# Eighteen products of a constant tile on TensorE ahead of the first QK pair

**Profile.** One profiled execution on the slowest core, in us unless ns is written; L12 is line 12 of the kernel. 1 busy time (PEld: TensorE's weight loads), 2 busy tenths in 40 slices (PEclk: granted clock), 3 DMA queues, 4 the chain that ended last, 5 costly groups with the idle time before them and its releaser, 6 DMA issues.

```text
span 344.2 us, 7066 instructions; the slowest of 8 cores (341.1 to 344.2 us)
## 1 busy us (share of the span) xinstructions
PE 317.3 (92%) x2928; PEld 177.8 (52%) x2928; DVE 251.0 (73%) x399; ACT 217.1 (63%) x281; POOL 207.3 (60%) x113
## 2 busy tenths in 40 slices
PE   0179999999999999999999999999899999999993
PEld 0124444444456666666666677654455545455451
DVE  2689576759557677777676779704789977998896
ACT  1180567757689999999999988803565431412174
POOL 2069944998969999999999998800141000203145
PEclk9999999999999999999999999999999999999999
DMA  7999381200004040404030110000000000000014
GB/s 166 295 343 345 99 203 42 55 9 0 2 0 94 3 93 2 93 2 93 3 94 2 33 32 3 4 0 0 2 0 2 2 0 2 0 2 0 2 62 183
DMA packets 8304, 20.35 MB, mean 59 GB/s; under 512 B 1616, under 2 KB 2000, under 8 KB 7632
## 3 DMA queue, kind: packets, MB, share of 16 engines
q1 hardware_dynamic: 8272, 19.90, 20.8%
HBM read 11.49 MB, written 2.10 MB: 39 GB/s over the span
## 4 chain that ended last, share of the span: by engine, by line
PE 54%; POOL 29%; DVE 6%; issue 5%; DMA 3%; ACT 2%; SPq 0%; POOLq 0%; DVEq 0%; ACTq 0%
POOL RP L1101 22%; PE PS L331 9%; PE PS L333 9%; PE PS L332 9%; POOL x_lo L1101 6%; DMA xn<-in_xT 3%; PE PS L377 3%; PE PS L427 3%; PE PS L767 2%; PE PS L763 2%; PE PS L388 2%; DVE R L1249 1%; ACT R L803 1%; PE PS L503 1%; PE PS L690 1%
## 5 line engine op out<-in xcount | busy, mean ns | idle before, releaser
L1221 DVE TENSOR_REDUCE mx<-PS 128x1 f32<-128x1024 f32 x64 | 78.2, 1223 | 31.3 <-PE PS L427 31.3
L1101 POOL TENSOR_TENSOR RP<-RP 128x1024 f16<-128x1024 f32 (+1 forms) x32 | 65.7, 2066 | 4.2 <-ACT RP L913 4.2
L504 PE MATMUL PS<-R 65*128 65x512 f16 x128 | 48.6, 380 | 0.0
L503 PE MATMUL PS<-R 128*128 128x512 f16 x128 | 48.5, 379 | 0.0
L913 ACT ACTIVATE RP<-PS 128x1024 f16<-128x1024 f32 x45 | 46.0, 1021 | 0.0
L523 PE MATMUL PS<-V,RP 128*128 128x65 f16 x384 | 40.1, 193 | 0.7 <-POOL RP L1101 0.7
L525 PE MATMUL PS<-V,RP 128*128 128x64 f16 x384 | 40.2, 194 | 0.0
L527 PE MATMUL PS<-V,RP 128*128 128x65 f16 x384 | 40.1, 192 | 0.0
L523 PEld LDWEIGHTS PS<-V,RP 128*128 128x128 f16 x384 | 35.7, 96 | 6.3 <-POOL RP L1101 0.8
L427 PE MATMUL PS<-R 128*128 128x512 f16 x128 | 38.2, 379 | 0.7 <-DVE R L1249 0.5
L907 ACT ACTIVATE RP<-PS 128x1024 f32<-128x1024 f32 x35 | 36.0, 1027 | 4.0 <-PE PS L504 1.5
(11 more groups left out here) (237 smaller groups left out, 838.0 us busy)
## 6 DMA issues: line engine op xcount, KB each, us to landing
R<-R SPq DMA_DIRECT2D x48, 128.0 KB, 2.5
R<-in_w SPq DMA_DIRECT2D x1, 2048.0 KB, 19.9
out<-R SPq DMA_DIRECT2D x8, 256.0 KB, 2.1
xn<-in_xT SPq DMA_DIRECT2D x3, 512.0 KB, 7.3
RP<-in_w_pairs SPq DMA_DIRECT2D x3, 512.0 KB, 13.3
RP<-in_w_v SPq DMA_DIRECT2D x1, 1024.0 KB, 12.9
R<-in_w_ffn SPq DMA_DIRECT2D x1, 1024.0 KB, 17.5
R<-in_w_out SPq DMA_DIRECT2D x1, 1024.0 KB, 18.6
```

Source lines behind the costliest of these rows:

```text
L503: pe.matmul(dst, K1r[:, s1, kt], Q1r[:, s1, half(hf)], start=True, stop=False)
L504: ins = pe.matmul(dst, K2r[0:D + 1, s2, kt], Q2r[0:D + 1, s2, half(hf)], start=False, stop=True)
L1101: nc.gpsimd.tensor_tensor(Pl[g % 4][:, cols], P32[g % 3][:, cols], Ph[g % 4][:, cols], ALU.subtract).then_inc(plo, 1)
L1221: vec.tensor_reduce(mx[:, h % 2, tt:tt + 1], PS[:, 6:8, :], AX.XY, ALU.max).then_inc(mx_red, 1)
```

**Timings so far.**

| | us |
|---|---|
| time, median of 2 runs | 345.36 (345.35 to 345.36) |
| profiled execution | 346.14 |
| span of its slowest core (core 3) | 344.2 |
| spans of the eight cores | 341.1 to 344.2 |
| TensorE busy (matmul) | 317.3 (92%) |
| VectorE, ScalarE, GpSimd busy | 251.0, 217.1, 207.3 |
| mean granted TensorE clock by core | 0.996 to 0.998 |

**Task.**

```python
# layer 0: group norm (32 groups), QKV, softmax attention with 8 heads, output projection, group norm, residual
h = group_norm(x, gn1_scale, gn1_offset)
q, k, v = split(einsum('nchw,oc->nohw', h, w_qkv) + b_qkv)
y = softmax(q*s @ (k*s).T) @ v
x = h + group_norm(einsum('nchw,oc->nohw', y, w_out) + b_out, gn2_scale, gn2_offset)
# layer 1: layer norm, linear attention with elu feature maps, then a feed-forward product
t = t + linear_attention(ln(t))
t = t + ffn(ln(t))          # signs of the centred weight, one scale, rounding to sevenths
```

**Change tried.** Eighteen products are added on TensorE. The weights are `cmean`, a 128x128 fp16 tile that holds 1/512 everywhere; the moving operand is its first column, read 512 times over; the result goes to PSUM bank 6 and is never read. Six stand after waits for the memsets and the third tile of x, in front of the wait for `gmat`; one stands between the product of the means and that of the variances; eleven stand behind the product of the variances, directly in front of `hi_hi(0)`.

```diff
+            def warm(n):
+
+                for _ in range(n):
+                    pe.matmul(PS[:, 6, :], cmean[:], cmean[:, 0:1].to_broadcast([P, 512]), start=True, stop=True)
+
+            pe.wait_ge(memsets, 4)
+            pe.wait_ge(x_in[2], 16)
+            warm(6)
             pe.wait_ge(c0_in, 32)
             group_mean(7, mv1, 0, CT, g1_mean_in, 1, g1_mean)
+            warm(1)
             group_var(7, gm, 0, CT, g1_var_in, 1, g1_var)
+            warm(11)
```

**After the run.** The kernel now needs 6.8% more time.

The changed kernel took 368.96 us (median of 11 runs) against 345.36 us, a ratio of 1.068 with a 95% interval of 1.067 to 1.069: slower by 23.6 us, where 343.4 had been forecast. The profiled execution took 368.5 us.

The account below looks back on a forecast made before the run. It took TensorE as the bound, with a first QK stage slowed by the 1.2 GHz clock. An earlier clock rise would end that stage at 24.0 instead of 26.04 us, saving 2.0 us: 343.4 us, range 342.4 to 344.6.

Parts of the forecast that it names:

- the kernel is bound by TensorE at the change: TensorE idles until 16.59 us and again until 19.74; afterwards it is never idle for long, waits running over its QK products.
- its first QK stage slowed by the 1.2 GHz clock: On core 3 sixteen products take 6.30 us, the next sixteen 3.62; the excess of 2.68 us is about 13 slow products.
- the clock rises inside the last eleven filler products: Eleven products starting at 16.6 us: rise at about 19.5, so 6.8 slow and 4.2 fast, ending at 20.4.
- the stage ends at 24.0: First QK stage on core 3, all fast in 3.6 us, ends at 24.0 instead of 26.04; saved 2.0 us.
- the saving passes to the end: After the first QK stage cores 1 and 3 both have 318.1 to 318.2 us left, so its loss reaches the end.
- The strongest way to slower: Constant-column filler doesn't count as activity, or the clock rises no sooner; the first QK stage is delayed 1.6 us, 346.9 us.

**Why the prediction was wrong.**

- Main cause. The filler made TensorE's clock rise before or at the start of the first QK stage instead of in its midst, so products of real data ran at 2.4 GHz on all cores from 18 to 20 us on. Four to nine microseconds after a core had begun them, its granted clock fell to 0.81 on nearly all cores and stayed there until about 186 us. The kernel went from 345.4 to 369.0 us; run again on another chip that leaves the kernel before at 345.7 us, it took 368.5, with 14 of 16 pairs of neighbouring cores fallen. On that chip, with 34 filler products in place of the last eleven, so that QK began only at 21.4 to 26.2 us, it took 349.5 us; with a filler product behind each real one of the first QK stage it took 347.7 us; and in neither did a core fall. That the load of the other engines at that time (casts, VectorE, GpSimd, DMA) is needed for the fall was argued and not shown.
- That the kernel is bound by TensorE at the change, and its first QK stage slowed by the 1.2 GHz clock: right. On core 3 the stage went from 6.30 us to 3.62.
- That the clock rises inside the last eleven filler products, at about 19.5 us, and the stage ends at 24.0: right in kind on four cores. On core 3 the rise came at about 19.6 us by the distance of the starts. But this group began at 15.4 us and not 16.6, and had nearly 10 slow products and not 6.8; the two misses offset in part, and the stage ended at 23.5. On three cores (2, 4, 6) the clock had risen before the group, on core 5 one product behind it.
- That the saving passes to the end, because about 318 us of work follow the stage: right for a core that keeps its clock. Cores 4 and 5 of the changed kernel ended the stage at 22.1 and 23.9 us and had 318.2 and 318.1 us left. The spared cores averaged 341.1 us where the cores before had 342.6, a gain of 1.5 us; 2.0 had been forecast for the slowest. It is wrong for the kernel, whose time is that of the slowest core.
- The step that failed is this one, which carried the sum to the end with the same 318 us left. It took the granted clock of the later stages, 0.996 to 0.998 before, as fixed. It isn't: it fell when real products came earlier, and the rest took 342.5 us on core 3 and 343.1 on core 1 (366.5 less 23.4).
- The strongest way to slower was sought in filler that doesn't raise the clock, 346.9 us. The danger lay in filler that does. Executions of the kernel before hold the sign for it: one of ten taken beside the changed kernel's took 368.24 us, and on the chip where the changed kernel was run again 3 of 28 pairs of cores fell with the kernel before as well, to the same 366 us. The profile that the prediction was read from shows none of these.
- The Trainium skill, "TensorE: Matmul & The Clock Gate", section "Seeing it yourself", tells of a peak-current limiter that takes a whole die to 13/16 of TensorE's clock once three of its cores run dense matmuls, and says that it is data-dependent, with all-zero and all-ones operands not tripping it. The level agrees with this trace: 0.81. The dependence on data agrees in kind: constants of 1/512 at full clock didn't trip it, where real operands did. The whole die does not agree: in the changed kernel cores 4 and 5 kept the clock while 6 and 7 of the same die lost it. Nor does its advice to budget 1.95 GHz for sustained dense matmuls on all cores: the kernel before holds 0.996 to 0.998 on eight cores for 340 us.

Left open: which of the other loads counts beside TensorE. With seven loads held back, so that the DMA was silent from about 21 to 26 us, 5 of 24 pairs still fell, at a time that no trace shows and on a chip that did not run the changed kernel; in the profiled execution 169 QK products in 18 to 24 us brought no fall. From 26 to 34 us real products ran at the full clock with VectorE, GpSimd and the DMA full and ScalarE idle, in the kernel before and with 34 filler products, and nothing fell; this points to ScalarE's casts. But with the casts moved, so that ScalarE was idle from 21.6 us, the clock fell at 24 us all the same, on a chip where the kernel before has lowered clocks as well; and in the changed kernel itself core 2 fell with its ScalarE idle for almost two microseconds. Why two pairs of cores with the same work part ways is not known, and that the limit is one of current was not measured.

**What to carry to other kernels.**

A kernel on all cores may owe its full granted clock to a slow start. Before speeding up a stretch in which all engines and the DMA are full, read the granted clock of every core over many executions, and price a loss of 0.19 of TensorE's pace for over 150 us against the microseconds to be won. Single executions of the kernel before with cores at 0.91 are a warning. The filler of constants cost no clock in these runs; the real products that it brought forward did. A change of this kind has to be timed on more than one chip.

**What the runs showed of the hardware.**

- The fall comes by pairs of neighbouring cores, not by die, and ends by itself while TensorE is still fully busy: at about 186 us on every fallen core of the profiled execution (186 to 188 on another chip), although falls began between 23 and 26.5 us. Its length isn't always the same: one execution had four cores at a mean clock of 0.84 and 391 to 392 us.
- On a third chip both kernels ran with mean clocks of 0.963 to 0.991 in most executions. The one trace of a variant of the changed kernel there shows repeated falls of some 15 us or less, the first at 24 to 28 us. The changed kernel was about 0.9 us faster there (ratio 0.9975 on 352.9 us), where it lost 23 us on two others.
- In some executions of the kernel before pairs fall too, on one chip at the same price: 366 us and a clock of 0.913 to 0.915. On another, in the one execution of 13 in which cores fell, they had 0.863 and 0.937, with 382 and 360 us.
- The profile's granted clock reads 1.00 for most cores through the first 19 us, when products start every 0.43 us, at 1.2 GHz. It showed 0.50 only behind a rise that was lost: with all filler at the start it reads 0.50 from 14 us on. The distance of the starts is the surer sign.
- One execution of the changed kernel had six cores at a pace of one product of 512 columns in 0.82 us, with spans of 1189 to 1190 us, and one at 1.32 us, with 1909 us; the profile gave their clock as 1.000. Its cause is unknown.
